# Two transformer layers on one core: the first attention written out, the feed-forward's next input prepared a chunk sooner

### What does this kernel compute?

```python
h = _layernorm(x, axis=-1) * (1 + ca) + sa
qkv = h @ w_qkv                                  # 16 heads of 128
logits = einsum('bkpsd,bktd->bkpst', q, k) * HEAD_DIM ** -0.5
x = x + ga * (softmax(logits) @ v).reshape(...) @ w_out
h = _layernorm(x, axis=-1) * (1 + cb) + sb
gate, up = h @ lut[gate_idx].T, h @ lut[up_idx].T      # 688 wide
x = x + gb * ((silu(gate) * up) @ lut[down_idx].T)
```

### What was edited?

- POOL, in the feed-forward: each pass waits until the halves of the next input are written (`h_ok`) before it clears its place and splits its weights. The eighth place is cleared in the first pass, the last `rstd_stage` is moved up by one pass, and `zero_ok` is given in the pass before the last.
- DVE, in the feed-forward: `prep_low` for the next input stands at chunk 4 and no longer at chunk 5 (not in the last input).
- TensorE, first attention: the loop over b is written out in the instruction stream.
- TensorE, feed-forward: the transposes of the next input come behind the first down product of chunk 3 and no longer ahead of it (not in the last input).

```diff
             for b in range(B):
-                rstd_stage(B + b + 1)
                 if b < B - 1:
+                    rstd_stage(B + b + 1)
                     next_input(b + 1)
-                else:
-                    pool.wait_ge(xn_ok, at(xn_ok, 2 * B))
-                link(nc.gpsimd.memset(zeros[b].bitcast(F32), 0.0))
+                pool.wait_ge(h_ok, at(h_ok, B + b + 1))
+                if b == B - 2:
+                    rstd_stage(2 * B)
+                if b == 0:
+                    link(nc.gpsimd.memset(zeros[B - 1].bitcast(F32), 0.0))
+                if b < B - 1:
+                    link(nc.gpsimd.memset(zeros[b].bitcast(F32), 0.0))
+                if b == B - 2:
+                    pool.sem_inc(zero_ok, 1)
                 job(b)
-            pool.sem_inc(zero_ok, 1)
             pool.wait_ge(down_done, at(down_done, B - 1, FK - 1))
...
-                if k == FK - 1 and cur and not final:
+                if k == 4 and cur and not final:
                     prep_low(b + B + 1, dst=coming)
...
             pe.wait_ge(pool_used, len(on_pool))
-            with pe.Fori(1, B - 1, 2) as b:
-                for side in (1, 0):
-                    for i in range(H0):
-                        head_step(b + 1 - side, i, h=h_sides[side])
-            for i in range(H0):
-                head_step(B - 1, i, h=h_sides[1])
+            for b in range(1, B):
+                for i in range(H0):
+                    head_step(b, i, h=h_sides[b % 2])
...
-                if k == (0 if final else 3) and cur:
+                if k == 0 and final:
                     prep(b + B + 1, xn_early, bank[4])
                 if k in (2, 3) and final:
                     narrow(0, k - 2, first=True, h=h_early)
                 if k == 3 and cur:
                     down(b, 0)
+                if k == 3 and cur and not final:
+                    prep(b + B + 1, xn_early, bank[4])
                 if k >= 3 and cur:
                     down(b, k - 2)
```

### Where does the old version spend its time?

How to read it: one execution, slowest core, us unless ns; L and a number is a source line. 1 busy time by engine, 2 the same in 40 slices (tenths; PEclk the granted TensorE clock), 3 DMA queues, 4 the chain that set the end, 5 groups by cost and what they waited for, 6 DMA issues and landing times.

```text
span 1369.2 us, 30270 instructions
## 1 busy us (share of the span) xinstructions
PE 1277.4 (93%) x10004; PEld 1220.5 (89%) x10004; DVE 1060.2 (77%) x2550; ACT 789.8 (58%) x2574; POOL 412.0 (30%) x325
## 2 busy tenths in 40 slices
PE   5999999999999999999799978989999987999998
PEld 5999999899998999999688867888888876999997
DVE  4778888688887878888656659999999984666665
ACT  4555555555555565555434448889899982333333
POOL 3433416051331606143344431333212223111211
PEclk9999999999999999999999979999999998999999
DMA  6510101000000100001332254444344400001101
GB/s 232 154 56 3 42 1 43 3 24 20 24 20 3 43 1 24 20 24 66 96 93 69 63 153 132 140 130 126 115 115 146 139 23 24 24 24 35 33 23 39
DMA packets 51252, 87.20 MB, mean 64 GB/s; under 512 B 4944, under 2 KB 25728, under 8 KB 51104
## 3 DMA queue, kind: packets, MB, share of 16 engines
q1 hardware_dynamic: 45552, 64.24, 15.6%
q0 software_dynamic: 5456, 21.61, 5.1%
q10 hardware_dynamic: 144, 0.02, 0.0%
HBM read 58.44 MB, written 30.02 MB: 65 GB/s over the span
## 4 chain that ended last, share of the span: by engine, by line
PE 68%; ACT 10%; DVE 10%; issue 6%; POOL 3%; DMA 2%; SPq 0%; DVEq 0%; ACTq 0%; POOLq 0%
PE bank L1419 58%; PE bank L1517 4%; ACT pt_f L824 3%; ACT work L824 3%; DVE nmax L1223 3%; ACT raw L833 1%; PE bank L1433 1%; PE bank L1410 1%; PE bank L1637 1%; DVE work L1243 1%; DMA v<-stack_rows 1%; PE bank L1715 1%; DVE spare L979 1%; DMA stack_rows<-qk 1%; ACT qk L784 1%
## 5 line engine op out<-in xcount | busy, mean ns | idle before, releaser
L539 POOL TENSOR_TENSOR raw<-raw 128x624 f32<-128x624 f32 x105 | 164.8, 1569 | 345.4 <-DVE raw L1074 341.6
L1419 PE MATMUL bank<-h,W 128*128 128x256 f32 x1728 | 241.5, 291 | 8.7 <-DVE h L995 6.8
L1419 PEld LDWEIGHTS bank<-h,W 128*128 128x128 f32 x1728 | 220.7, 195 | 9.7 <-issue 4.4
L740 ACT ACTIVATE ot<-bank 128x256 fp32r<-128x256 f32 x128 | 49.3, 385 | 199.3 <-PE bank L1419 199.3
L1419 PE MATMUL bank<-h_work,W 128*128 128x256 f32 x1032 | 142.5, 287 | 10.6 <-issue 6.6
L1223 DVE TENSOR_REDUCE nmax<-bank 128x2 f32<-128x256 f32 (+1 forms) x256 | 129.3, 547 | 13.3 <-PE bank L1623 13.3
L1419 PEld LDWEIGHTS bank<-h_work,W 128*128 128x128 f32 x1032 | 128.5, 190 | 11.9 <-issue 11.9
L745 ACT ACTIVATE bank<-bank,nmax 128x256 f32<-128x256 f32 x256 | 114.2, 446 | 16.4 <-DVE nmax L1056 15.2
L1419 PE MATMUL bank<-pt,W 128*128 128x256 f32 x816 | 120.2, 285 | 1.7 <-DVE pt L1351 0.7
L824 ACT ACTIVATE work<-bank,nmax 128x128 f32<-128x128 f32 (+1 forms) x256 | 106.8, 465 | 22.5 <-DVE nmax L1223 22.4
L1419 PE MATMUL bank<-qk 128*128 128x256 f32 x768 | 114.8, 286 | 4.6 <-DVE work L1081 4.5
(11 more groups left out here) (193 smaller groups left out, 3082.5 us busy)
## 6 DMA issues: line engine op xcount, KB each, us to landing
stack_rows<-qk SPq DMA_DIRECT2D x64, 256.0 KB, 3.0
x_cur<-x_steps SPq DMA_DIRECT2D x32, 256.0 KB, 3.0
W<-stack_rows SPq DMA_DIRECT2D x16, 512.0 KB, 4.1
spare<-x_steps POOLq DMA_DIRECT2D x25, 256.0 KB, 3.2
raw<-wqkv SPq DMA_DIRECT2D x12, 512.0 KB, 4.5
x_steps<-xn SPq DMA_DIRECT2D x24, 256.0 KB, 2.2
v<-stack_rows SPq DMA_DIRECT2D x32, 128.0 KB, 4.2
W<-stack_rows SPq DMA_DIRECT2D x32, 128.0 KB, 4.5
```

What stands on the lines that cost most here:

```text
L539: nc.gpsimd.tensor_tensor(decoded, decoded, entries(j), ALU.add).then_inc(pchain, 1)
L740: nc.scalar.activation(ot[:, n % 4, 0, :], bank[4][:, 0:T], ACT.Copy).then_inc(o_hi, 1)
L1419: ins = nc.tensor.matmul(ps, w(j, wp), m(j, mp), start=(first and j == 0 and a == 0), stop=(last and j == n - 1 and a == 2), **kw)
```

### How long did it take before?

| | |
|---|---|
| median of three runs | 1370.07 us (1369.93 to 1372.97) |
| profiled execution: its time | 1370.72 us |
| profiled execution: span | 1369.2 us |
| PE busy | 1277.4 us (93%) |
| DVE busy | 1060.2 us (77%) |
| POOL busy | 412.0 us (30%) |
| share of the chain that ended last: PE, ACT, DVE, issue, POOL | 68, 10, 10, 6, 3% |
| DVE cast to the high half (L993 into `h`): least, median, longest | 416, 420, 1506 ns |
| feed-forward 0, first products to the last down product | about 667 to 794 us |

### What was expected?

The matrix engine was taken to bound both changed stages, so only its idle stretches could be won: 4.5 us in the attention plus 6.1 us net in the feed-forward, 10.6 us, giving 1359.5 us, between 1354 and 1364.5.

### What happened to the run time?

The changed kernel took 1350.81 us (median of 4 runs, 1350.07 to 1351.42), the kernel before 1370.0 us beside it (1368.48 to 1372.97, 4 runs).

What follows compares the result with a forecast made beforehand.

Steps and rivals of the forecast that it cites:

- both places: First attention, where the matrix engine's loop jumps back twice, and feed-forward, where it waits at changes of input: 4.5 and 6.1 us.
- I count 4.5 us: First attention: writing out the matrix engine's loop wins back 4.5 us of 5.2 us idle; other engines' jumps may show.
- The feed-forward loop still jumps back twice: I leave 1.3 us each: Feed-forward: two loop jumps, until now hidden in the waits for the halves, give back 1.3 us each.
- About 0.2 us per batch: Feed-forward: POOL's splits beside the chunks' low-half subtraction cost the matrix engine about 0.2 us per batch, 1.4 us.
- Up to 10.1 us: Feed-forward: gain from waits for the low half (4.0 and 3.8 us, six changes) and ahead of transposes (2.3 us).
- The slower side: Feed-forward: POOL's splits delay two low-half subtractions per batch by 1.3 us, 18 us, ending near 1374 us; slower: chance 0.03.

### Why the prediction fell short

The direction was right and both places were right, but four terms of the sum had the wrong size; the forecast counted 10.6 us, measured were 19.2.

The main cause of the outcome is the feed-forward: one input took 15.3 us of TensorE from first product to first product, and takes 13.2 (698.89 to 714.19 before, 701.32 to 714.49 after). The stage fell from 129.2 to 117.1 us. Of the 2.1 us per input, 1.5 are won because the two halves of the next input, its high part and its low rest, are complete 2 us before TensorE takes them, where it had stood waiting for them. The second cause is the first attention, 7.2 us when it alone was written out (1361.95 against 1369.17 us).

- **"I count 4.5 us" for the attention: too small.** The forecast took the two pauses of TensorE at the jumps of its loop, 5.2 us, and gave a little back. It left out what follows a pause: the granted clock was 0.53 of full for 2.8 us behind the second one, and 0.85 for 2.6 us behind that, by these shares about 1.7 us more. With that, and DVE's own jump coming to light (2.06 us on DVE, about 0.5 on TensorE), each jump cost 3.3 to 3.4 us net.
- **"The feed-forward loop still jumps back twice: I leave 1.3 us each" failed.** In the changed kernel no wait for the halves hides TensorE's jumps any more. The two inputs that end with one (688.02 to 701.32 and 714.49 to 727.76) took 13.30 and 13.27 us, the input between them, which ends without one, 13.17. From the start of the last six products ahead of the jump to the first behind it went 0.81 us both times, and 0.82 where there is no jump (713.67 to 714.49). A jump there costs a tenth at most.
- **"About 0.2 us per batch" of POOL's weight splits reaching TensorE, 1.4 us: too large.** The subtraction that makes the low half of a chunk is stretched beside them, to 1.2 us (1.05 in the forecast). It ends 0.05 us before TensorE's products start, as TensorE is busy with the new input's twelve products, which start on time. About 0.1 us is lost in each of four inputs, 0.4 us in all. Held back less, POOL does reach TensorE: with POOL's order put back alone, it waited 4.4 us for low halves over six inputs.
- **"Up to 10.1 us" for the waits of the feed-forward: mis-sized.** The sum took the waits for the low half at six changes of input, 7.8 us, and those ahead of the transposes, 2.3 us. There are seven changes, not six: the seventh's wait of 1.38 us stood in the list of waits under "issue". And idle time as listed is shorter than the time lost, because the end of a matmul is modelled with its tail. In the kernel before (first a line of the waits, then the timeline of PE):

```profile
PE bank L1419 <- issue: 1.4, 1, 1.4
```

```profile
710.30 0.88 PE L1419 MATMUL bank<-pt,W 128*128 128x256 f32 x6
711.02 0.88 PE L1419 MATMUL bank<-h,W 128*128 128x256 f32 x6
711.96 0.98 PE L1419 MATMUL bank<-pt,W 128*128 128x256 f32 x6
714.19 1.68 PE L1419 MATMUL bank<-h_work,W 128*128 128x256 f32 x12 [1.25 <-DVE h_work L995]
```

Behind the six down products that start at 711.96, the next products could have started 0.72 us later, as behind the six at 710.30, and started 2.23 us later, at 714.19. That is 1.51 us lost, and 1.25 us listed. About 0.6 us more per input lay in waits too short to be seen as a group: transposes that start 0.75 us after the ones before them (706.18 and 706.93) and not 0.36, and the down products at 711.96, which start 0.94 us behind the products ahead of them and not 0.72. The 2.3 us ahead of the transposes were not won as listed: the waits in the steady inputs went, but the list has 2.3 us again, in the first, the second and the last input.

The sum by starts: 11.5 us over the six inputs from the second to the seventh, 1.6 us in the first, 1.0 us lost in the last, where the transposes of the attention's first input now wait 0.90 us: 12.1 us. The first input could have given more. Its first 48 products took 8.6 us and not 7.5, as the granted clock was 0.50 for 5.7 us (before 0.61 for 2.6 us, then 0.78 for 3.0). With POOL's order put back alone they took 7.3 us, so this is not the change's doing in every run.

The slower side, where POOL's splits would delay the down chunks by 1.3 us twice per input, did not come: with POOL behind the halves it is the 0.1 us above, and even with POOL's old order the wait was 0.5 to 0.9 us once per input.

Of the three moves in the feed-forward, each taken back alone cost 2.1 us (POOL's order), 4.1 us (the halves' chunk) and 2.6 us (the place of the transposes) of that stage in the trace; in measured time the medians were 3.2, 4.3 and 3.3 us above the changed kernel's, measured beside another set of runs. For POOL's order and for the halves the runs scatter, from 1350.73 to 1356.84 and from 1351.92 to 1357.09 us, and the intervals of all three ratios touch the changed kernel's, so that the shares in the time stay uncertain. Clearer are the steady inputs, third to sixth, from start to start: 13.2 to 13.3 us in the changed kernel, 13.7 to 14.2 with POOL's order put back, 13.5 to 13.6 with the halves put back, 13.6 to 13.7 with the transposes put back, 15.3 in the kernel before. The three together without the attention, or one of them alone on the kernel before, were not run.

### What carries over to other kernels?

Where the busiest engine waits for a hand-over, count what is lost from start to start against the same group of instructions elsewhere, and look at the granted clock behind the pause; the listed idle time is a lower bound of both. A hand-over can be freed by doing it earlier or by keeping a rival engine out of its way. Here either, beside the moved transposes, gave more than half of the gain of a steady input: 15.3 us fell to 13.7 to 14.2 with the first and to 13.5 to 13.6 with the second, and to 13.2 with both. Put the rival's work right behind the hand-over, where the waiting engine has a long run of its own. Before a loop of the bounding engine is written out, look at TensorE around its jump: here the loop with the long body stood 2.5 to 2.7 us there, and the one with the short body nothing.

### What did the hardware show that was not expected?

A jump on TensorE cost a tenth of a microsecond at most in a short loop and over 3 us in a long one. Between two jumps the attention's loop has at least 1200 recorded matmuls and the feed-forward's 220, each with a weight load. The transfers of instructions differ with it. Around the attention's second jump of the kernel before (414.5 to 421 us), DMA queues, their packets, MB and share:

```profile
DMA packets 3, 0.04 MB, mean 6 GB/s; under 512 B 0, under 2 KB 0, under 8 KB 0
## 3 DMA queue, kind: packets, MB, share of 16 engines
q8 instruction: 2, 0.03, 2.2%
q14 instruction: 1, 0.01, 0.4%
```

Around a jump of the feed-forward's loop (711 to 717 us) in the same kernel:

```profile
DMA packets 389, 0.76 MB, mean 127 GB/s; under 512 B 28, under 2 KB 261, under 8 KB 389
## 3 DMA queue, kind: packets, MB, share of 16 engines
q0 software_dynamic: 140, 0.52, 30.7%
q1 hardware_dynamic: 249, 0.24, 12.1%
```

In the first, the three packets are instructions; the view puts one at about 416.0 us, where TensorE stops (it stands from 416.17 to 418.70), and two at about 418.7 and 419.2, where it goes on. With the loop written out the same stretch has one such packet, of q14. Around the jump of the short loop there is none. The profile doesn't say for which engine a packet is, and no run here changed a loop's length alone, so that the length is the reason is argued, not shown. The Trainium skill, "Runtime: NRT & Kernel Launch", section "Instruction fetch mechanics", says that instructions are fetched ahead in sequence only, and that a taken branch to a place that is not in the buffer stalls until it is fetched; the packets at the long loop's jump and their absence at the short one's agree with that.

The second was the clock: in the kernel before, the pauses of TensorE of 2.70 and 2.53 us were followed by stretches at 1.2 GHz (granted clock 0.50 from 262 to 265 us and 0.53 from 418.6 to 421.4), while the pauses of about 1.25 us at the changes of input were not (1.00 from 683.55 to 729.45 us).
